# Gates of x computed in the first sum and added on VectorE in Node update

## The diff under test

`sum_in_first` now also takes x block by block in 98 of its 208 steps: a transpose, a 384-wide product with W_hh and a 1-row product for b_hh on TensorE, three copies on ScalarE, and a store to `gates_of_x` in DRAM. `node_update` loads these rows beside those of x, and TensorE no longer transposes x or multiplies it. VectorE adds the r and z part to the gates in SBUF ahead of the sigmoid, and its statistics are taken one block later, between the other operations. The orders on TensorE and ScalarE are also new. The core of the diff:

```diff
+        self.gates_x = dram("gates_of_x", [NPAD, 3 * D])
 ...
@@ sum_in_first: sync @@
-            with sp.Fori(0, TURNS_P) as i:
-                for g in range(LOOK):
-                    sp.wait_ge(s_acc, i * (LOOK * HALF) + (HALF * (g + 1) + 2 * BANKS))
-                    load_ids(i * LOOK + (g + LOOK), g)
+            for first, turns, per, first_x in stretches:
+                with sp.Fori(0, turns) as t:
+                    for g in range(LOOK):
+                        u = t * LOOK + (first * LOOK + g)
+                        sp.wait_ge(s_acc, t * (LOOK * HALF) + (first * LOOK * HALF + HALF * (g + 1) + 2 * BANKS))
+                        load_ids(u + LOOK, g)
+                        if g < per:
+                            b = t * per + (first_x + g)
+                            sp.wait_ge(s_gxc, b + 2)
+                            sp.dma_start(c.gates_x[bass.ds(b * P, P), :], gates_s[g % 2]).then_inc(s_gxo[g % 2], 16)
 ...
@@ sum_in_first: scalar @@
+            def take_x(t, per, first_x):
+                for g in range(per):
+                    b = t * per + (first_x + g)
+                    act.wait_ge(s_xt, b + 1)
+                    nc.scalar.copy(x_t, turned).then_inc(s_xtc, 1)
+                    nc.scalar.copy(x_s, c.p3_x[:, bass.ds(b + 1, 1), :].rearrange("p o d -> p (o d)")).then_inc(s_xs, 1)
+                    act.wait_ge(s_gx, b + 1)
+                    act.wait_ge(s_gxo[g % 2], t * (16 * (per // 2)) + 16 * ((first_x + g) // 2))
+                    nc.scalar.copy(gates_s[g % 2], gates).then_inc(s_gxc, 1)
+
+            act.wait_ge(s_x, 32)
+            nc.scalar.copy(x_s, c.p3_x[:, 0, :]).then_inc(s_xs, 1)
+            for first, turns, per, first_x in stretches:
+                if per:
+                    with act.Fori(0, turns) as t:
+                        take_x(t, per, first_x)
 ...
@@ sum_in_first: tensor @@
+            def turn_x(b):
+                pe.wait_ge(s_xs, b + 1)
+                pe.wait_ge(s_xtc, b + 1)
+                nc.tensor.transpose(turned, x_s, c.ident).then_inc(s_xt, 1)
+
+            def gates_of_x(b):
+                pe.wait_ge(s_xtc, b + 2)
+                pe.wait_ge(s_gxc, b + 1)
+                nc.tensor.matmul(gates, x_t, c.weight(W_HH, 3 * D), start=True, stop=False, skip_group_check=True)
+                nc.tensor.matmul(gates, c.ones_f[0:1, :], c.rows[0:1, B_HH * D:(B_HH + 3) * D], start=False, stop=True,
+                                 skip_group_check=True).then_inc(s_gx, 1)
+
+            def turn(i, t, per, first_x):
                 for g in range(LOOK):
                     u = i * LOOK + g
+                    if g < per:
+                        turn_x(t * per + (first_x + g))
 ...
+                    if g < per:
+                        gates_of_x(t * per + (first_x + g))
 ...
@@ node_update: sync @@
+                sp.dma_start(gs[j % XSLOTS], c.gates_x[bass.ds((b + XSLOTS) * P, P), :]).then_inc(s_in[j % XSLOTS], 16)
 ...
@@ node_update: vector @@
+            def add_gates_of_x(i, j):
+                n, b = j % 2, i * TURN + j
+                dve.wait_ge(s_gate, b + 1)
+                dve.wait_ge(s_in[j % XSLOTS], i * 64 + 32 * (j // XSLOTS + 1))
+                nc.vector.tensor_tensor(rz_in[n], gates[n][:, 0:2 * D], gs[j % XSLOTS][:, 0:2 * D], ALU.add).then_inc(s_rzx, 1)
+
+            def moments_of(b, part):
+                y = flat(nodes[:, bass.ds(b, 1), :])
+                if part == 0:
+                    dve.wait_ge(s_y, b + 1)
+                    dve.sem_inc(s_go, 1)
+                    return step.mark(nc.vector.bn_stats(st, y))
+                if part == 1:
+                    dve.sem_inc(s_go, 1)
+                    return step.mark(nc.vector.bn_aggr(st2, st))
+                return nc.vector.tensor_copy(flat(mv[:, bass.ds(b, 1), :]), st2).then_inc(s_var, 1)
+
+            def gru(i, j, following=True):
                 n, b, x = j % 2, i * TURN + j, xs[j % XSLOTS]
                 y = flat(nodes[:, bass.ds(b, 1), :])
                 dve.wait_ge(s_sig, b + 1)
-                step.link(nc.vector.tensor_tensor(t1, cand[n][:, 0:D], rz[n][:, 0:D], ALU.mult))
+                reset = step.mark(nc.vector.tensor_tensor(t1, gs[j % XSLOTS][:, 2 * D:3 * D], rz[n][:, 0:D], ALU.mult))
+                stats = moments_of(b - 1, 0) if j else None
+                step.wait(reset)
                 nc.vector.tensor_tensor(t2, gates[n][:, 2 * D:3 * D], t1, ALU.add).then_inc(s_pre, 1)
+                if following:
+                    add_gates_of_x(i + (j + 1) // TURN, (j + 1) % TURN)
+                if j:
+                    step.wait(stats)
+                    pair = moments_of(b - 1, 1)
                 step.mark(nc.vector.scalar_tensor_tensor(keep, rz[n][:, D:2 * D], 1.0, x, ALU.add, ALU.mult))
                 dve.wait_ge(s_tanh, b + 1)
-                step.link(nc.vector.scalar_tensor_tensor(drop, rz[n][:, D:2 * D], 1.0, t3, ALU.subtract, ALU.mult))
+                dropped = step.mark(nc.vector.scalar_tensor_tensor(drop, rz[n][:, D:2 * D], 1.0, t3, ALU.subtract, ALU.mult))
+                if j:
+                    step.wait(pair)
+                    moments_of(b - 1, 2)
+                step.wait(dropped)
                 nc.vector.tensor_tensor(y, keep, drop, ALU.subtract).then_inc(s_y, 1)
-                dve.wait_ge(s_y, b + 1)
-                dve.sem_inc(s_go, 1)
-                step.link(nc.vector.bn_stats(st, y))
-                dve.sem_inc(s_go, 1)
-                step.link(nc.vector.bn_aggr(st2, st))
-                nc.vector.tensor_copy(flat(mv[:, bass.ds(b, 1), :]), st2).then_inc(s_var, 1)
-
+                if j == TURN - 1:
+                    for part in range(3):
+                        mark = moments_of(b, part)
+                        if part < 2:
+                            step.wait(mark)
+
+            add_gates_of_x(0, 0)
 ...
@@ node_update: tensor @@
             def transposes(i, j):
                 n, b = j % 2, i * TURN + j
                 pe.wait_ge(s_mean, 2 * b + 2)
-                pe.wait_ge(s_in[j % XSLOTS], i * 32 + 16 * (j // XSLOTS + 1))
-                pe.wait_ge(s_tc, 2 * b + 2)
                 nc.tensor.transpose(turned[n][:, 0:P], m_in[n], c.ident)
                 nc.tensor.transpose(turned[n][:, P:2 * P], m_out[n], c.ident)
-                nc.tensor.transpose(turned[n][:, 2 * P:3 * P], xs[j % XSLOTS], c.ident)
                 nc.tensor.matmul(turned[n][0:9, 3 * P:4 * P], has[:, bass.ds(b, 1), :, :].rearrange("p o c k -> p (o c k)"),
                                  c.ident_b[:, :], start=True, stop=True).then_inc(s_t, 1)
 
-            pe.sem_inc(s_tc, 4)
+            def gate(i, j):
+                n, b = j % 2, i * TURN + j
+                pe.wait_ge(s_pre, b + 1)
+                pe.wait_ge(s_tc, 2 * b + 2)
+                in_t, out_t = (m_t[n][:, k * P:(k + 1) * P] for k in range(2))
+                nc.tensor.matmul(gates[n][:, 0:3 * D], in_t, c.weight(W_IH1, 3 * D), start=True, stop=False,
+                                 skip_group_check=True)
+                nc.tensor.matmul(gates[n][:, 0:3 * D], out_t, c.weight(W_IH2, 3 * D), start=False, stop=False,
+                                 skip_group_check=True)
+                nc.tensor.matmul(gates[n][:, 0:3 * D], has_t[n], rows9[:, 0:3 * D], start=False, stop=True,
+                                 skip_group_check=True).then_inc(s_gate, 1)
+
             pe.sem_inc(s_pre, 2)
             pe.wait_ge(s_folded, 2)
             pe.wait_ge(s_bias, 2)
             pe.wait_ge(s_rc, 4)
-            transposes(0, 0)
+            for j in range(2):
+                transposes(0, j)
             for at in range(3):
                 pe.wait_ge(s_biases[at], 32)
-            def gate(i, j):
-                n, b = j % 2, i * TURN + j
-                pe.wait_ge(s_pre, b + 1)
-                pe.wait_ge(s_tc, 2 * b + 6)
-                in_t, out_t, x_t = (m_t[n][:, k * P:(k + 1) * P] for k in range(3))
-                nc.tensor.matmul(gates[n][:, 0:3 * D], in_t, c.weight(W_IH1, 3 * D), start=True, stop=False,
-                                 skip_group_check=True)
-                nc.tensor.matmul(gates[n][:, 0:3 * D], out_t, c.weight(W_IH2, 3 * D), start=False, stop=False,
-                                 skip_group_check=True)
-                nc.tensor.matmul(gates[n][:, 0:2 * D], x_t, c.weight(W_HH, 2 * D), start=False, stop=False,
-                                 skip_group_check=True)
-                nc.tensor.matmul(gates[n][:, 0:3 * D], has_t[n], rows9[:, 0:3 * D], start=False, stop=True,
-                                 skip_group_check=True)
-                nc.tensor.matmul(cand[n][:, 0:D], x_t, c.weight(W_HH + 2), start=True, stop=False)
-                nc.tensor.matmul(cand[n][:, 0:D], has_t[n], rows9[:, 3 * D:4 * D], start=False,
-                                 stop=True).then_inc(s_gate, 1)
-
             with pe.Fori(0, TURNS_N - 1) as i:
                 for j in range(TURN):
```

(110 more changed lines are left out.)

## What the kernel has to compute

```python
a_in  = seg_mean((x @ W_in.T  + b_in)[src],  dst)
a_out = seg_mean((x @ W_out.T + b_out)[dst], src)
a  = concatenate((a_in, a_out), axis=1)
gi = a @ w_ih.T + b_ih            # 384 wide: i_r, i_z, i_n
gh = x @ w_hh.T + b_hh            # 384 wide: h_r, h_z, h_n
r, z = sigmoid(i_r + h_r), sigmoid(i_z + h_z)
n  = tanh(i_n + r * h_n)
h  = layernorm(x + (1.0 - z) * n + z * x)
# then a message pass over the edges, a second sum and a layernorm
```

## Baseline

| | |
|---|---|
| time, median of 3 runs | 13868.63 us (13867.22 to 13868.66) |
| the profiled execution | 13870.48 us, its span 13868.8 us |
| busy in the span | TensorE 69%, VectorE 49%, ScalarE 24%, GpSimd 70% |
| first sum, GpSimd gather (L748) | 1664 of 943 ns, 1570.0 us busy, 530.5 us idle before them, 485.1 of it "issue" |
| Node update, ScalarE, mean ns of one | copy of 384 columns 462, cast 249, scales 396 and 384, sigmoid 382, tanh 309 |
| Node update, VectorE, mean ns of one | 128-wide sums and products 282 to 292, statistics 294, their aggregate 184, copy of the pair 169 |
| first sum, VectorE, mean ns of one | 128-wide sum 293, 1024-wide comparison 1212 |

### One profiled run, no edit

How to read it: one execution, slowest core, us unless ns; L and a number is a source line. 1 busy time by engine, 2 the same in 40 slices (tenths; PEclk the granted TensorE clock), 3 DMA queues, 4 the chain that set the end, 5 groups by cost and what they waited for, 6 DMA issues and landing times. The chain is left out here.

```text
span 13868.8 us, 276106 instructions
## 1 busy us (share of the span) xinstructions
PE 9561.2 (69%) x66687; PEld 8327.3 (60%) x66688; DVE 6803.3 (49%) x22115; ACT 3265.7 (24%) x8316; POOL 9731.2 (70%) x10253
## 2 busy tenths in 40 slices
PE   3666665666666666665777777787777777777775
PEld 2444443555555555554677776467777767777775
DVE  6444444333333333333777777544444444444444
ACT  0000000222222222222000000344444444444443
POOL 3777775777777777777777777027777777777773
PEclk9555555777787788777999999899999999999997
DMA  6822222333333333333677777223333344333336
GB/s 196 296 55 55 55 55 54 107 107 107 108 107 107 108 107 107 107 108 106 179 189 188 187 189 175 42 77 80 79 80 80 80 73 80 80 79 80 80 80 77
DMA packets 2203950, 1492.86 MB, mean 108 GB/s; under 512 B 1343192, under 2 KB 1996792, under 8 KB 2202101
## 3 DMA queue, kind: packets, MB, share of 16 engines
q0 software_dynamic: 381456, 791.28, 21.2%
q1 hardware_dynamic: 1778362, 579.32, 18.1%
q10 hardware_dynamic: 43942, 120.50, 2.4%
HBM read 1118.29 MB, written 483.56 MB: 115 GB/s over the span
## 5 line engine op out<-in xcount | busy, mean ns | idle before, releaser
L1632 POOL DMA_INDIRECT p<-q_rows,small x3560 | 3359.2, 944 | 1693.7 <-issue 1039.4
L995 POOL DMA_INDIRECT edges_a<-ring,small x1664 | 1596.5, 959 | 589.3 <-issue 503.2
L995 POOL DMA_INDIRECT edges_b<-ring,small x1664 | 1596.8, 960 | 507.2 <-issue 503.2
L1127 POOL DMA_INDIRECT ring<-in_x,ring x1664 | 1570.2, 944 | 542.8 <-issue 523.0
L748 POOL DMA_INDIRECT ring<-in_x,ring x1664 | 1570.0, 943 | 530.5 <-issue 485.1
L1670 PE MATMUL bank<-ring 128*128 128x256 f32 x3560 | 1266.6, 442 | 947.5 <-DVE p L1594 939.9
L786 PE MATMUL bank<-ring 128*128 128x129 f32 x3328 | 1282.3, 492 | 757.0 <-DMA ring<-in_x,ring 533.8
L786 PEld LDWEIGHTS bank<-ring 128*128 128x128 f32 x3328 | 828.4, 311 | 1176.3 <-DMA ring<-in_x,ring 592.7
L1594 DVE TENSOR_TENSOR p<-bank,p 128x512 f32<-128x512 f32 x890 | 573.6, 686 | 1816.5 <-DMA p<-q_rows,small 1805.6
L925 PE MATMUL bank<-ident_b,ring 128*128 128x128 bf16 x3332 | 420.8, 265 | 1486.8 <-DVE ring L880 1486.8
L949 PE MATMUL bank<-p,ring 128*128 x6656 | 1346.6, 366 | 127.1 <-issue 64.8
(11 more groups left out here) (248 smaller groups left out, 17085.3 us busy)
## 6 DMA issues: line engine op xcount, KB each, us to landing
p<-edges_b SPq DMA_DIRECT2D x525, 262.0 KB
p<-edges_a SPq DMA_DIRECT2D x520, 262.0 KB
ring<-bonds_by_dst SPq DMA_DIRECT2D x3344, 32.0 KB
bonds_by_dst<-in_bond ACTq DMA_DIRECT2D x5, 20625.0 KB, 163.5
ring<-edges_a SPq DMA_DIRECT2D x1792, 33.0 KB
ring<-edges_b SPq DMA_DIRECT2D x1792, 33.0 KB
p<-q_rows,small POOLq DMA_INDIRECT x3560
ring<-in_x,ring POOLq DMA_INDIRECT x3328
```

The lines of the kernel that those rows point to most:

```text
L995: pool.indirect_dma_start(out=c.edges[s], out_offset=bass.IndirectOffsetOnAxis(ap=pos[:, k:k + 1], axis=0), in_=rec[:, k, :], in_offset=No ...
L1127: pool.indirect_dma_start(out=gath[:, at, 0:D], out_offset=None, in_=c.ins["x"], in_offset=bass.IndirectOffsetOnAxis(ap=ids[g][:, 0, k:k + ...
L1632: pool.indirect_dma_start(out=gath[g][:, k, :], out_offset=None, in_=c.q_dram, in_offset=bass.IndirectOffsetOnAxis(ap=gidx[g][:, k:k + 1], ...
```

## A guess before measuring

In Node update a closed ring of 4.16 us a block was to replace TensorE's bound of 3.39: 75 us more, 13944 us at full clock, plus 30 us for some half clock. Predicted 13975 us, range 13915 to 14130.

## Timing with the edit

Run time went up by 1.6%.

The changed kernel takes 14099.32 us (median of 8 runs, 14091.81 to 14101.77) against 13870.17 us for the kernel before (8 runs, 13867.22 to 13875.68): a ratio of 1.0165, 95% interval 1.0154 to 1.0176. It is 229 us slower. The profiled execution took 14105.81 us, its span 14104.1 us. The time lies inside the range of the prediction, but the loss is over twice the 106 us of its likeliest case.

The account below looks back on a forecast made before the run.

Parts of the forecast that it names:

- The first sum costs nothing: First sum by dst: GpSimd's gathers set the pace, so the new transpose and products, about 3.0 us, are charged nothing.
- TensorE bound the block before, the ring bounds it after: Node update: TensorE took 3.39 us a block before; afterwards a closed circle through ScalarE, TensorE and VectorE takes 4.16 us.
- the order alone: Node update: the closed circle at full clock costs 0.77 us more in each of 98 blocks, 75 us, giving 13944 us.
- The half clock for only a small share: Node update: half clock throughout makes the ring some 6.4 us, 290 us more; only 30 us added for a small share.
- The strongest way to the other side: Node update: engines overlap more than the ring allows, the block falls to VectorE's 2.9 us, 48 us less, 13820 us.

## Afterwards

### Why the prediction was right in direction and wrong in size

The change moves the product of x with W_hh into the first sum, stores it, adds it on VectorE in Node update, and reorders TensorE and ScalarE there. The prediction was 13975 us, 106 us slower than before; measured were 14099 us, 229 us slower.

**The main cause.** All of the loss is in Node update, which grew from 440.5 to 676.3 us, and the larger part of it is TensorE's clock. The block of Node update is now a ring: sigmoid, copy, scales of a later block (ScalarE), transposes of that block, gates (TensorE), the added sum (VectorE), and the next sigmoid. TensorE waits in it 1.97 us a block for ScalarE, and the granted clock is 0.58 there instead of 1.00. A block takes 5.84 us on average instead of 3.44. Two terms make this up, over the 97 intervals between 98 blocks:

- The ring itself. With TensorE's wait filled in the first 84 blocks by products that nobody reads, the clock went back to 1.00, a block took 4.34 us there and the kernel 13966.75 us: (4.34 - 3.46) x 97 = 85 us. The means in both terms are over the first 84 intervals, where the filler is.
- The half clock. (5.85 - 4.34) x 97 = 147 us. In that same kernel the last blocks have no filler, and there the clock was 0.56 and five of the last 13 intervals were 6.15 us again.

And ScalarE's order is what closes the ring in this form: with its scales moved ahead of the sigmoid, and nothing else changed, the kernel took 13855.23 us, 244 us less than the changed kernel.

**The first sum costs nothing: right.** The step was that GpSimd's gathers set the pace and TensorE has the room. The stage took 2088.9 us against 2088.8, with 195 us more of TensorE's busy time, at nearly the same clock, 0.51 against 0.52. The prediction had 3.0 us for the added products and the transpose of a block; in the trace, from 902.88 to 906.14 us, they take 3.3 us of TensorE in a row, and GpSimd waited for TensorE 11.6 us in the whole stage, against 21.6 before.

**TensorE bound the block before, the ring bounds it after: right.** The ring was put together from durations before as 4.16 us at full clock; measured with the gap filled, 4.31 in the steady part. Most of the difference sits in the gates, 1.72 us forecast against 1.82 from the start of the first product to the end of the last (8989.69 to 8991.51 us): the forecast was pieced together from overlapping records of the kernel before. For the order alone 75 us were forecast, and about 85 measured.

**The half clock for only a small share: wrong, and the step that failed.** The prediction worked out a ring of 6.4 us at half clock throughout, 290 us more than before. Of these, 75 us are the ring at full clock, which it charged as such; for the clock itself, (6.4 - 4.16) x 98 = 220 us at the most, it charged 30 us as "a small share". That term measured 147 us, five times as much: the clock was 0.58 over a 200 us window, so five sixths of the time were at the low level. The price of a block at half clock was a little too high, 6.4 us against 6.15, mainly because the transposes took 0.82 us (8935.12 to 8935.94 us) and not 1.0. An estimate from these rows, 0.84 of the time at (6.15 - 4.31) us more for 97 blocks, gives 150 us, close to the 147.

No reason was given for a small share, and the row that was cited pointed the other way: the first sum kept TensorE busy 60% of the time at clock 0.52, and the ring was forecast to leave it busy about half of the time. The row does not settle it either, since the kernel with the scales ahead of the sigmoid has TensorE busy 71% of the time at clock 0.98. That the fall of the clock cost the 147 us is shown; what makes it fall in one loop and not in another stays open.

**The strongest way to the other side: not met, not even with the scales moved.** The prediction gave 2.9 us a block if VectorE set the pace, 13820 us. With the scales ahead of the sigmoid it is 3.26 us and 13855 us. VectorE is busy 115 of 200 us then, about 1.9 us a block where the prediction had 2.5, so it isn't the bound; a shorter ring of gates 1.83, sum 0.45, sigmoid 0.33, copy 0.25 and cast 0.40 us is. TensorE lost 1.1 us of work a block, and the block became 0.13 us shorter.

That kernel is 15 us faster than the kernel before, and 9 us of it lie in Node update, 431.5 us against 440.5. How much comes from ScalarE's table loads was not tried on its own. The traces show twelve of 1283 ns in this loop before, two in each of its six trips, and one after. Before the change the three intervals around each of the five later trips' starts took about 5.36, 2.76 and 3.28 us instead of 3.39 each, 1.2 us more together, so by estimate the loads cost at most about 6 us. That they went with the new order of ScalarE is argued and not shown.

### What to carry to other kernels

When an engine is relieved that was the bound, write down the circle of waits, from an operation to the same one a block later, through every engine in program order; one operation placed behind another on an in-order engine (here two scales behind a copy) can put both it and all that needs it into the circle. Then price the circle at both levels of TensorE's clock. If TensorE waits in every turn of it, don't charge the lower level as a small share without a row of a like loop that shows it: here 1.97 us of wait in 6.15 went with a clock of 0.58, and 0.95 us in 3.26 with 0.98. A cheap test for which of the two one pays is to fill TensorE's wait with products that nobody reads. If the kernel gets faster, as here by 133 us, it is the clock.

### What the runs showed of the hardware

Among the kernels with the new order in Node update, TensorE's clock stood lower where its waits were longer. The kernel with 1.97 us of wait a block of 6.15 had 0.58 over its window; the one with 0.95 us a block of 3.26 had 0.98; the ones with a filler 1.00. This does not carry over to another loop: in the first sum of the changed kernel TensorE's waits for the gathers were 0.48 us on average (431.3 us in 898 waits), and the clock was 0.51. Busy share doesn't order the cases either: 141.78 of 200 us were busy at clock 0.98, and in the first sum 1507 of 2089 us at 0.51, nearly the same share. Busy time itself stretches at the lower clock: the two 384-wide products and the 9-row one take 3.36 us there (8929.79 to 8933.15 us) and 1.82 us at clock 1.00, in the kernel with the filled ring.

The clock has two levels in this case. Of the 97 intervals of the changed kernel 43 are 6.1 us or more, the others mostly between 5.1 and 6.1, and of two neighbouring windows in such a shorter one the first shows 1.00 and the next 0.50:

```profile
8939.00:8942.00 3.00, 0.93 (x5) 0.50 (x5) 1.89 (x9) 1.73 (x6) 0.00 (x0) 1.00 0.06 19
8942.50:8945.00 2.50, 2.29 (x4) 0.52 (x3) 0.06 (x1) 0.00 (x0) 0.00 (x0) 0.50 0.18 66
```

So the clock of 0.58 is a mean of two levels, with (0.58 - 0.50) / 0.50, a sixth of the time, at the full one. The Trainium skill, TensorE: Matmul & The Clock Gate, section "A second HAM failure mode: psum-queue depth-cycling", tells of another kernel, with bf16 products, in which frequent short idle times between groups of matmuls made the clock (HAM is the page's name for what gates it) go back and forth between its two levels. This case's trace agrees: one wait of about 2 us in each block, and a clock that alternates between 0.50 and 1.00. But with 0.95 us in each block of 3.26 it stayed at 0.98.
